# Moving the rounding of a weight tile to another engine, regrouping early matmuls, and moving two rounding copies one block later

**Profile.** One profiled execution on the slowest core, in us unless ns is written; L12 is line 12 of the kernel. 1 busy time (PEld: TensorE's weight loads), 2 busy tenths in 40 slices (PEclk: granted clock), 3 DMA queues, 4 the chain that ended last, 5 costly groups with the idle time before them and its releaser, 6 DMA issues.

```text
span 731.1 us, 13206 instructions
## 1 busy us (share of the span) xinstructions
PE 655.3 (90%) x4816; PEld 532.6 (73%) x4816; DVE 452.5 (62%) x942; ACT 353.8 (48%) x781; POOL 238.4 (33%) x251
## 2 busy tenths in 40 slices
PE   5898999899978778776999989999888999999998
PEld 3666667688866555544566558999877999999996
DVE  3779887011027386767777536448896877777703
ACT  3267667566643133232667575232276555655400
POOL 6654522600000600047765212000144455555400
PEclk9999999999999989986999989999999999999999
DMA  7856650790000234015676633000002566666313
GB/s 262 270 167 152 196 139 23 299 387 15 0 0 1 98 124 113 1 39 126 150 150 122 157 46 136 38 2 1 1 1 87 188 206 205 204 204 205 110 30 115
DMA packets 61348, 87.17 MB, mean 119 GB/s; under 512 B 17257, under 2 KB 50665, under 8 KB 60265
## 3 DMA queue, kind: packets, MB, share of 16 engines
q1 hardware_dynamic: 60496, 85.90, 39.0%
q10 hardware_dynamic: 800, 0.59, 0.3%
HBM read 63.54 MB, written 18.73 MB: 113 GB/s over the span
## 4 chain that ended last, share of the span: by engine, by line
PE 73%; DVE 14%; issue 5%; ACT 3%; POOL 2%; DMA 2%; ACTq 0%; DVEq 0%; POOLq 0%
PE ps L1100 71%; DVE keep L2034 2%; DMA keep<-in_x 1%; PE ps L1106 1%; DVE keep L2045 1%; DVE keep L2042 1%; DVE keep L2027 1%; ACT vp L772 1%; DVE G L2247 1%; DVE mcol L1846 1%; DVE hhi_s L2174 1%; ACT keep L800 0%; DVE att L2172 0%; ACT ps L896 0%; DVE keep L2267 0%
## 5 line engine op out<-in xcount | busy, mean ns | idle before, releaser
L1100 PE MATMUL ps<-keep 128*128 128x120 bf16 (+7 forms) x473 | 60.5, 257 | 20.0 <-DVE keep L2034 14.8
L1100 PE MATMUL ps<-thi,whi 128*128 128x256 f32 x256 | 73.8, 288 | 3.7 <-POOL tlo L702 2.1
L1100 PE MATMUL ps<-thi,wlo 128*128 128x256 f32 x256 | 72.4, 283 | 0.0
L1100 PE MATMUL ps<-tlo,whi 128*128 128x256 f32 x256 | 72.1, 282 | 0.0
L1100 PEld LDWEIGHTS ps<-keep 128*128 128x128 bf16 (+1 forms) x473 | 34.1, 112 | 41.4 <-DVE keep L2034 26.4
L896 ACT ACTIVATE ps<-ps 128x256 f32<-128x256 f32 x128 | 47.6, 372 | 33.9 <-PE ps L1100 33.8
L1008 ACT ACTIVATE att<-ps 128x512 f32<-128x512 f32 x48 | 28.6, 595 | 65.6 <-PE ps L1100 65.4
L562 POOL TENSOR_TENSOR kbr<-khi,keep 128x616 fp32r<-128x616 f32 x32 | 39.7, 1263 | 61.3 <-PE ps L1100 59.0
L1100 PE MATMUL ps<-xhi,phi 128*128 128x512 f32 x128 | 50.9, 397 | 2.9 <-ACT ps L896 2.9
L1100 PEld LDWEIGHTS ps<-thi,whi 128*128 128x128 f32 x256 | 48.5, 190 | 5.8 <-issue 3.1
L1100 PE MATMUL ps<-xlo,phi 128*128 128x512 f32 x128 | 50.3, 393 | 0.0
(11 more groups left out here) (252 smaller groups left out, 1853.0 us busy)
## 6 DMA issues: line engine op xcount, KB each, us to landing
q_rows<-qhi SPq DMA_DIRECT2D x32, 256.0 KB, 2.7
big<-in_piw SPq DMA_DIRECT2D x4, 2048.0 KB, 13.4
qpair<-q_rows SPq DMA_DIRECT2D x8, 768.0 KB, 5.7
qhead<-q_rows SPq DMA_DIRECT2D x8, 768.0 KB, 7.5
q_rows<-qlo SPq DMA_DIRECT2D x16, 256.0 KB, 2.9
att<-in_wg SPq DMA_DIRECT2D x8, 512.0 KB, 3.9
att<-in_wu SPq DMA_DIRECT2D x8, 512.0 KB, 4.8
att<-in_wd SPq DMA_DIRECT2D x8, 512.0 KB, 5.6
```

What stands on the lines that cost most here:

```text
L1100: return pe.matmul(out, lhsT, rhs, start=start, stop=stop, skip_group_check=True)
```

**Old kernel.**

- median of 3 executions: 733.08 us
- the profiled execution: time / span in the trace: 733.08 us / 731.1 us
- TensorE (PE) matmul busy: 655.3 us, 90%
- VectorE (DVE) busy: 452.5 us, 62%
- ScalarE (ACT) busy: 353.8 us, 48%
- GpSimd (POOL) busy: 238.4 us, 33%
- chain that ended last, by engine: PE 73%, DVE 14%, issue 5%, ACT 3%, POOL 2%, DMA 2%
- mean granted TensorE clock: 0.972 of full
- early products in block 6, first two start at: 101.66 and 101.90 us
- pattern split in block 5: ACT `phi` / POOL `plo`: 0.63 us at 94.6 / 1.27 us at 95.3

**Computes.**

```python
h = x + tanh(g_xattn[i]) * attention_i(layernorm(x), ctx)     # softmax over 77 keys
x = h + tanh(g_ffn[i]) * ffn_i(layernorm(h))
# ffn_0 begins with
input_acts = gelu(einsum('bsd,nd->bsn', x, input_patterns))   # 2048 patterns; then a mean over s, top_k ...
# ffn_1: router logits, 16 routed experts, and the shared one
logits = einsum('bsd,ed->bse', x, gate_w)
shared = einsum('bsf,df->bsd', gelu(einsum('bsd,fd->bsf', x, Ws_g)) * einsum('bsd,fd->bsf', x, Ws_u), Ws_d)
```

**Change tried.** Four edits. (1) The split of the first pattern half-tile is done by VectorE (copy, then subtract) instead of ScalarE and GpSimd, in block 5 after `low_part(3)`, and so just ahead of `divide(5, 1)`. (2) VectorE's split of the second half-tile moves from after `divide(7, 1)` to block 6 after `low_part(4)`, ahead of `divide(6, 1)`. (3) The six early products of blocks 6 and 7 are issued as two groups of three instead of three groups of two; the group that stood ahead of `weigh_values(n, 1)` is gone, and its products stand in the first two places. (4) `round_shared(0)` and `round_shared(1)` on ScalarE move from the end of block 14 into block 15, behind the exponentials of pairs 0, 1 and of pairs 4, 5.

```diff
 # GpSimd, attend
-                    if n == B - 3:
-                        pool.wait_ge(phi_done, 1)
-                        pool.wait_ge(xt_ps, B)
-                        pool.tensor_tensor(plo[:, 0], pat[:, 0], words(phi)[:, 0], ALU.subtract).then_inc(pat_split, 1)
 # ScalarE, attend
                     exponentials(n, (0, 1))
+                    if n == 2 * B - 1:
+                        round_shared(0)
...
-                    if n == B - 3:
-                        act.wait_ge(kbr_done, B)
-                        act.wait_ge(pat_in[0], 16)
-                        act.activation(phi[:, 0], pat[:, 0], ACT.Copy).then_inc(phi_done, 1)
                     exponentials(n, (4, 5))
+                    if n == 2 * B - 1:
+                        round_shared(1)
...
-                    if n == 2 * B - 2:
-                        round_shared(0)
-                        round_shared(1)
 # TensorE
-            def acts_group(u, g, bank, products=range(3 * DC)):
+            def acts_group(u, g, bank, chunks=range(DC)):
                 at = 256 * (u % 2)
-                for j in products:
-                    c, (pp, xx) = j // 3, ((phi, xhi), (phi, xlo), (plo, xhi))[j % 3]
...
+                for c in chunks:
+                    for pp, xx in ((phi, xhi), (phi, xlo), (plo, xhi)):
...
-            def early_acts(g, part):
-                if part == 0:
+            def early_acts(g, c):
+                if c == 0:
                     pe.wait_ge(pat_split, 1)
                     pe.wait_ge(max_done, 2 * B)
                     pe.wait_ge(xlo_done, 2 * g + 2)
-                acts_group(0, g, EARLY_BANK[0, g], range(2 * part, 2 * part + 2))
+                acts_group(0, g, EARLY_BANK[0, g], (c,))
...
-                    if layer == 0 and m >= hi:
-                        early_acts(m - hi, 2)
                     weigh_values(n, 1)
 # VectorE, attend_first
                     divide(n, 0)
                     if n >= 2:
                         low_part(n - 2, R_BANK + 1)
+                    if n == B - 3:
+                        dve.wait_ge(kbr_done, B)
+                        dve.wait_ge(xt_ps, B)
+                        split_patterns(0, 0, None)
+                    if n == B - 2:
+                        split_patterns(0, 1, None)
...
             attend_first()
             divide(7, 1)
-            dve.wait_ge(pat_split, 1)
-            split_patterns(0, 1, None)
             low_part(6, 0)
```

More of the change, by code:

```diff
@@ L1246, in project_values @@
                 ins.then_inc(v_ps, 1)
-            def acts_group(u, g, bank, products=range(3 * DC)):
+            def acts_group(u, g, bank, chunks=range(DC)):
                 at = 256 * (u % 2)
-                for j in products:
-                    c, (pp, xx) = j // 3, ((phi, xhi), (phi, xlo), (plo, xhi))[j % 3]
-                    ins = mm(ps[:, bank, :], pp[:, u // 2, at + P * c:at + P * c + P], xx[:, c, 512 * g:512 * g + 512],
-                             j == 0, j == 3 * DC - 1)
-                if 3 * DC - 1 in products:
+                for c in chunks:
+                    for pp, xx in ((phi, xhi), (phi, xlo), (plo, xhi)):
+                        ins = mm(ps[:, bank, :], pp[:, u // 2, at + P * c:at + P * c + P],
+                                 xx[:, c, 512 * g:512 * g + 512],
+                                 c == 0 and xx is xhi and pp is phi, c == DC - 1 and pp is plo)
+                if DC - 1 in chunks:
                     ins.then_inc(ia_ps, 1)
-            def early_acts(g, part):
-                if part == 0:
+            def early_acts(g, c):
+                if c == 0:
                     pe.wait_ge(pat_split, 1)
```

**Forecast.** The prediction took TensorE to bound the kernel over the whole span, though it waits for others where the change acts. Terms 1.7 + 1.1 + 0.9 - 0.15 gave +3.6 us, or 736.6 us, range 732.0 to 741.0.

**Outcome.** New time over old: 1.0094, so slower.

The changed kernel took 741.11 us (median of 20 executions, 735.27 to 746.78) against 734.52 us of the kernel before (20 executions, 730.49 to 743.32): ratio 1.0094, 95% interval 1.0068 to 1.012, slower by 6.6 us by the medians. The profiled execution took 738.46 us, with a span of 736.7 us in the trace. Forecast were 736.6 us, with a range of 732.0 to 741.0. Of the 4.5 us between forecast and median, 1.4 us are the starting point: the forecast added its terms to 733.08 us, the median of three executions of the kernel before, and twenty have 734.52. The twenty executions of the changed kernel lie in two groups, ten from 735.27 to 739.76 us with a mean granted clock of 0.969 to 0.977, and ten from 742.45 to 746.78 us with 0.961 or 0.963; the median falls into the gap between them.

A forecast was written before the change was run, and what follows sets the result against it.

The forecast's parts named there:

- Block 7, forecast +1.1 us: In block 7, VectorE's second split directly ahead of the divide delays project_out(6) by the full 1.1 us.
- Block 6, forecast +1.7 us: In block 6, early products wait for the first split until about 104.1 us, scores and exponentials queue behind: +1.7 us.
- The freed places buy nothing: Blocks 5 to 7: relieving ScalarE and GpSimd, and removing products ahead of weigh_values and the split after divide(7, 1), gains little.
- The layer 1 term, forecast +0.75 us: Moved rounding copies delay block 15's exponentials by about 0.9 us; moving them out of block 14 gives back perhaps 0.15.
- the strongest way to over 1% slower: TensorE's idle stretch in block 6 lowers its clock; two blocks add about 4 us, 741 us; over 1% slower 0.12.
- the side case's 741 us: Total if block 6's idle stretch lowers TensorE's clock: two blocks at block 15's pace add about 4 us.

**Why the time went past the forecast.**

**Main cause.** VectorE's two splits of the pattern tile were put directly ahead of the divides that TensorE's projections wait for, and TensorE's early products, with the scores queued behind them, had to wait for the first one. By waits alone this costs 3.0 of the 6.6 us between the medians: the three intervals between the last four projections of layer 0 took 30.64 us instead of 27.66, in an execution at full clock there. In three of four traces of the changed kernel TensorE's 2.4 us of idle time was also followed by half clock in block 6, for another 1.2 to 2.4 us; the four traces lost 3.0, 4.2, 4.4 and 5.3 us in these intervals. With the first split alone put back on ScalarE and GpSimd the kernel took 738.8 us against 736.3 before (ratio 1.004), with the products alone moved behind the scores 737.9 against 736.3 (1.0014), and with the wait kept but filled with useless matmuls 737.9 against 742.9 for the changed kernel on the same chip.

**Block 7, forecast +1.1 us: right.** The interval up to its projection grew from 8.81 to 9.96 us. With the second split put back behind the last divide the 1.25 us of idle time ahead of the projection were gone.

**Block 6, forecast +1.7 us: right at full clock.** It was 1.82 us. TensorE waited 2.41 to 2.43 us in the four traces, and ScalarE's exponentials queued up behind, as forecast.

**The freed places buy nothing: right.** With both the regrouped products and the emptied place kept, and only the first split put back, the interval of block 6 was 9.99 us against 10.00 before. The place ahead of the last value product remained a wait for ScalarE, and a longer one (0.73 us ahead of its weight load, before 0.46).

**The layer 1 term, forecast +0.75 us: too large, and not seen in the whole time.** It was +0.9 us for exponentials that wait for the first moved copy, less 0.15 us given back in the block before. The wait is real and smaller. Counted from the block's first exponential, TensorE's scores of pairs 4 and 5 came at 2.65 to 2.68 us in all nine traces with the copies moved and at 2.02 us in both without, and the projection at 3.46 to 3.67 us against 3.01 and 3.02. What was given back cannot be told apart: the block's first scores started 6.7 to 8.6 us behind the projection before them in the traces with the copies moved, and 7.3 to 7.4 us in the two without. Moving the rounding copies alone gave 733.4 us against 736.3, ratio 0.9966 (0.9934 to 0.9999), so not a loss but if anything a gain. Where a gain would come from, no trace shows.

**The step that failed: TensorE's clock stood at nothing in the sum.** The forecast named it only as the strongest way to over 1% slower, "TensorE's new idle stretch in block 6 brings its clock down", priced at about 4 us for two blocks, which gives 741 us. The half clock came in block 6 and not in block 7, at 1.2, 1.4 and 2.4 us in three of four traces and at nothing in the fourth, 1.2 us on average. Since the forecast itself had TensorE idle from 102 to about 104.1 us, a half clock there belonged in the sum with a good chance. In long executions the larger part of the loss lay in stages that the forecast did not speak of: the longest trace of the changed kernel lost 2.4 us to half clock in block 6 and 6.7 us, against the trace of before, behind layer 0's last projection, at a lower granted clock there. Ten of the twenty executions had a mean granted clock of 0.963 or less and took 742.5 to 746.8 us, the other ten 735.3 to 739.8. Among the latter the median is 737.8 us, 3.3 us over before, where the sum said 3.6.

That the side case's 741 us meets the measured 741.11 is luck. It had the clock at 4 us in two blocks; measured were 1.2 us on average in one, and the rest is made up by other stages and by the 1.4 us by which the forecast's starting value, a median of three executions, lay under the median of twenty. The measured median lies 0.1 us above the range.

The Trainium skill, "TensorE: Matmul & The Clock Gate", section "Part 1: The HAM clock gate", says that the monitor's window runs freely and does not start anew with the kernel, and that the place at which a kernel's clock first rises varies between runs for that reason. The traces here show such a spread for the fall of the clock, without showing its reason: one and the same wait of 2.42 us was followed at once by half clock in one execution (first product 0.79 us) and by 1.8 us at full clock in another (0.50 us).

**What stays open.** Waits and half clock in block 6 add up to 4.2 us, the mean of the four traces, and the medians say 6.6, 8.7 and 9.6 us in three sets. Whatever is beyond lay behind layer 0's last projection, from where the four traces took 608.4, 609.6, 612.2 and 615.1 us for the same work. Against the trace of before the longest of them lost 2.5 us up to project_out(13) in layer 1, 1.9 us from there to project_out(15), and 2.3 us behind it. Its granted clock was 0.92 from 213 to 429 us and 0.80 from 429 to 455, where a trace of 609.6 us had 0.93 and 0.86. The same part took 615.3 us in a trace with the first split put back, where TensorE had no wait for it and no half clock in block 6, and 616.8 us in one with the wait filled. So the wait is not needed for such an execution. It may make one more frequent: on one chip six of 13 executions of the changed kernel had a mean granted clock of 0.965 or less, three of 12 with the second split put back, one of 12 with the wait filled, and one of 34 of the kernel before. But the half clock in block 6 itself takes up to 0.004 off this mean, the numbers are small, and the mechanism was not settled.

**What to carry to other kernels.**

Work moved to an engine that is busy 62% of the span can still land in the one place where another engine waits for it: read the releaser of the consumer's wait and count what stands ahead of that release, not the engine's mean load. An instruction stream that runs in order pays for a wait with everything queued behind it; moving six products behind the scores that did not depend on the split brought the time to 1.6 us over before, where the same chip had 5.6 us with the products in place, and took no work from the busy engine. Useless matmuls in a wait that cannot be removed are worth a try. When a forecast leaves TensorE idle for a couple of microseconds, put the price of its half clock in the sum with a chance, and take slack only from stretches whose granted clock is known. When executions fall into two groups some 8 us apart, a median of three is a poor starting value and a median of twenty can lie where no execution does.

**What the runs showed of the hardware.**

The same wait of 2.41 to 2.43 us on TensorE was followed by no stretch at half clock in one of four executions of the changed kernel, and by one in three; intervals of the same work then were 11.82, 12.26, 12.99 and 13.60 us. Two variants with the same wait of 2.42 us had one trace of each kind (11.83 us with the rounding copies put back, 13.60 us with the second split put back). Nine useless matmuls in that wait, at 0.23 us start to start, cost nothing measurable (11.86 us against 11.82 and 11.83 us), and in the one trace no half clock followed in block 6. In the variant whose products stood behind the scores, holes of 0.45 and 0.20 us between the scores were followed by half clock too.

VectorE's copy of the 128x512 tile took 0.58 to 0.61 us directly behind low_part's subtract, which reads PSUM, and 0.43 us, the median, in the pattern network: the split cost 1.2 us in place and not 1.1.
